# A spectral graph kernel: products accumulated in PSUM, three narrow Sturm rounds, and 22 pairs beside the reflection steps

### What is the reference?

```python
def layer0(h, adj, W1, W2, W3):            # W1 256x512, W2 512x1024, W3 1024x256
    weighting = adj * adj
    h = relu(weighting @ (h @ W1))
    h = relu(weighting @ (h @ W2))
    return weighting @ (h @ W3)

def layer1(h, A, W1, b1, W2, b2):          # W1 256x128, W2 128x256
    deg = A.sum(0) + A.sum(1) - diagonal(A)
    L_norm = rsqrt(deg)[:, None] * (diag(deg) - A) * rsqrt(deg)[None, :]
    _, U = eigh(L_norm)
    out = relu((U.T @ h) @ W1 + b1) @ W2 + b2
    return U @ out

x = x + layer0(relu(layernorm(x)), adj, ...)
x = x + layer1(relu(layernorm(x)), adj, ...)
```

### Which lines change?

Sturm rounds: three of 7 points (14 wide) take the place of two of 20 (40 wide); the interval then shrinks by 8 x 8 x 8 = 512 where it shrank by 21 x 21 = 441. One more pair, 22 in place of 21, is done beside the steps. P6 is accumulated in the bank that holds P1, P3 on P5, P7 on P6 and P4 on P7, and the seven products are made in another order; 6 GpSimd additions for a pair are left of 14, and 6 relu passes of 8, as P4's copy to SBUF applies its relu. The points where TensorE serves VectorE within pairs 30 and 31 stay. The diff, without the bookkeeping of the placement:

```diff
@@ -13,8 +13,8 @@
 NB = N // P
 LAST = N - 2
 C0 = 16
-KS = 20
-ROUNDS = 2
+KS = 7
+ROUNDS = 3
 REFINE = 2
 ROUNDS_OF = 16
 TWO_WAY = P // ROUNDS_OF
...
@@ -222,8 +223,8 @@
         GROUPS = [(n, n + 1, 11, 0.54) for n in range(8)]
-        GROUPS += [(8, 10, 12, 0.54), (10, 11, 12, 0.54), (11, 12, 13, 0.54), (12, 16, 12, 0.54), (16, 20, 14, 0.54),
-                   (20, 21, 13, 0.54)]
+        GROUPS += [(8, 10, 12, 0.54), (10, 11, 12, 0.54), (11, 12, 12, 0.54), (12, 20, 12, 0.54), (20, 21, 11, 0.54),
+                   (21, 22, 11, 0.54)]
         WITH_STEPS = GROUPS[-1][1]
         FIRST_STEP = [sum((b - a) * n for a, b, n, _ in GROUPS[:g]) for g in range(len(GROUPS))]
@@ -249,7 +250,7 @@
                 for m in range(2 if st == "hid" else SIZE[st])]
         SEVEN_FROM = 0
-        PRODUCTS = [(p, half) for p in ("P1", "P6", "P5", "P7", "P3", "P4", "P2") for half in range(2)]
+        PRODUCTS = [(p, half) for p in ("P1", "P5", "P6", "P3", "P7", "P2", "P4") for half in range(2)]
         UNITS7 = [("agg", j, 0) for j in range(2)] + [("hid", j, q) for j in range(2) for q in range(NB)]
         UNITS7 += [("agg2", j, q) for q in range(H1B // 2) for j in range(2)]
         UNITS7 += [(p, half, 0) for p, half in PRODUCTS]
@@ -306,11 +307,10 @@
         S_TURNS = [(n, half) for half in range(2) for n in (1, 2, 3, 4)]
-        ADDS = [(name, half) for name in ("U2", "U4") for half in range(2)]
-        ADDS += [(name, half) for half in range(2) for name in ("U3", "C22")]
-        ADDS += [(name, half) for name in ("C12", "C21", "C11") for half in range(2)]
-        LAST_OF = {"U2": "P6", "C11": "P2", "U4": "P5", "U3": "P7", "C22": "P7", "C12": "P3", "C21": "P4"}
-        FINS = [(name, half) for name in ("C22", "C12", "C21", "C11") for half in range(2)]
+        ADDS = [(name, half) for name in ("C12", "C22", "C11") for half in range(2)]
+        LAST_OF = {"C12": "P3", "C22": "P7", "C11": "P2"}
+        ONTO = {"P6": "P1", "P3": "P5", "P7": "P6", "P4": "P7"}
+        FINS = ADDS
         ADD_AT = {a: n for n, a in enumerate(ADDS)}
         FIN_AT = {a: n for n, a in enumerate(FINS)}
...
@@ -518,15 +516,10 @@
             def add_products(pair, n):
                 name, half = ADDS[n]
-                p1, u2, p5 = kept("P1", half), kept("P6", half), kept("P5", half)
-                c11, c12, c21, c22 = (hid2_block(c, half) for c in ("C11", "C12", "C21", "C22"))
-                dst, a, b = {"U2": (u2, p1, u2), "C11": (c11, p1, c11), "U4": (p5, u2, p5), "U3": (u2, u2, c22),
-                             "C22": (c22, p5, c22), "C12": (c12, p5, c12), "C21": (c21, u2, c21)}[name]
-                after = {"U2": None, "C11": None, "U4": "U2", "U3": "U4", "C22": "U3", "C12": "U4", "C21": "U3"}[name]
+                block_ = hid2_block(name, half)
+                other = kept({"C12": "P6", "C22": "P5", "C11": "P1"}[name], half)
                 pool.wait_ge(evac, done7(pair) + AT7[LAST_OF[name], half, 0] + 3)
-                if after:
-                    pool.wait_ge(added, len(ADDS) * pair - len(ADDS) * SEVEN_FROM + ADD_AT[after, half] + 1)
-                pool.tensor_tensor(dst, a, b, ALU.add).then_inc(added, 1)
+                pool.tensor_tensor(block_, other, block_, ALU.add).then_inc(added, 1)
             for j in range(2):
                 ln_minus_mean(0, j)
@@ -579,15 +572,13 @@
                 for n in range(1, 5):
                     sum_of_moving(pair, n)
+                if more:
+                    for j in range(2):
+                        ln_minus_mean(pair + 1, j)
+                    for j in range(2):
+                        ln_scale(pair + 1, j)
                 for n in range(len(ADDS)):
-                    if more and n == 0:
-                        for j in range(2):
-                            ln_minus_mean(pair + 1, j)
-                    if more and n == 2:
-                        ln_scale(pair + 1, 0)
                     add_products(pair, n)
-                if more:
-                    ln_scale(pair + 1, 1)
             with pool.Fori(WITH_STEPS, PAIRS - 1) as t:
                 strassen_sums(t, True)
@@ -675,7 +666,7 @@
                 if (stage, j) == ("P7", 0):
                     act.wait_ge(turn_s, 4 * pair - 4 * SEVEN_FROM + 4)
                 act.activation(dst.rearrange("p a n -> p (a n)"), ring[i % 4][:, :],
-                               ACT.Relu if stage == "hid" else ACT.Copy).then_inc(evac, 1)
+                               ACT.Relu if stage in ("hid", "P4") else ACT.Copy).then_inc(evac, 1)
             def finish(pair, n):
@@ -765,7 +756,7 @@
                     ins.then_inc(h2_ready, 1)
             LN_AFTER = {0: [(0, 0)], 1: [(0, 1)], 3: [(1, 0)], 4: [(1, 1)], 6: [(2, 0)]}
-            FINS_AFTER = {9: [0], 10: [1], 12: [2, 3], 13: [4, 5, 6, 7]}
+            FINS_AFTER = {8: [0], 9: [1], 10: [2], 11: [3], 13: [4, 5]}
             def pair_body(pair, more, joins=False, norms=False):
                 for f, (i, part, parts) in enumerate(FRAGS7):
@@ -1146,7 +1137,7 @@
                                               step[:, 0:1], lo[:, :].unsqueeze(2).to_broadcast([P, NB, KS]),
                                               ALU.mult, ALU.add))
                 sturm_counts(points[:, :, :].rearrange("p a c -> p (a c)"), NB * KS, ps[2])
-                link(dve.tensor_tensor(below_j[:, :, :], cnt[:, :].rearrange("p (a c) -> p a c", a=NB),
+                link(dve.tensor_tensor(below_j[:, :, :], cnt[:, 0:NB * KS].rearrange("p (a c) -> p a c", a=NB),
                                        index[:, :].unsqueeze(2).to_broadcast([P, NB, KS]), ALU.is_le))
                 link(dve.tensor_reduce(found[:, :], below_j[:, :, :], AX.X, ALU.add))
                 link(dve.scalar_tensor_tensor(lo[:, :], found[:, :], step[:, 0:1], lo[:, :], ALU.mult, ALU.add))
@@ -1416,7 +1407,7 @@
                     return sum([group(half[c], [(w2[:, d, P * (2 * q + c):P * (2 * q + c) + P], agg2T[:, j, d, :])
                                                 for d in range(H1B)]) for c in range(2)], [])
                 if stage == "g3":
-                    order = ((0, 1, 4, 5, 2, 3, 6, 7), (2, 3, 6, 7, 0, 1, 4, 5))[j] if seven_ else range(H2B)
+                    order = (0, 1, 4, 5, 2, 3, 6, 7) if seven_ else range(H2B)
                     return sum([group(half[m], [(hid2T[:, j, d, P * m:P * m + P], w3[:, d, :]) for d in order])
                                 for m in range(NB)], [])
                 if stage[0] == "P":
@@ -1425,8 +1416,8 @@
                                    "P3": (weight_sum(j, 4), b22), "P4": (w2_block(j, 1, 1), moving_sum(4)),
                                    "P5": (weight_sum(j, 1), moving_sum(1)), "P6": (weight_sum(j, 2), moving_sum(2)),
                                    "P7": (weight_sum(j, 3), moving_sum(3))}[stage]
-                    return sum([group(half[c], [(left[:, d, P * c:P * c + P], right[:, d, :]) for d in range(2)])
-                                for c in range(2)], [])
+                    return [(half[c], left[:, d, P * c:P * c + P], right[:, d, :],
+                             stage not in ONTO and (c, d) == (0, 0), d == 1) for c in range(2) for d in range(2)]
                 return sum([group(half[m], [(weightT[:, b, P * m:P * m + P], g3[:, j, b, :]) for b in range(NB)])
                             for m in range(NB)], [])
@@ -1473,12 +1464,14 @@
                 stage, j, _ = UNITS7[i]
                 if first == 0:
                     unit_waits7(pair, i)
-                if stage == "g3" and first in (0, 4):
-                    block_ = (("C11", "C21"), ("C22", "C12"))[j][first // 4]
+                if stage == "g3" and (j, first) == (0, 4):
+                    pe.wait_ge(evac, done7(pair) + AT7["P4", 1, 0] + 3)
+                elif stage == "g3" and first in (0, 4):
+                    block_ = (("C11",), ("C12", "C22"))[j][first // 4]
                     pe.wait_ge(fin, len(FINS) * pair - len(FINS) * SEVEN_FROM + FIN_AT[block_, 1] + 1)
                 mms = unit_matmuls(i, True)
                 for dst, a, b, start, stop in mms[first:last]:
-                    ins = pe.matmul(dst, a, b, start=start, stop=stop)
+                    ins = pe.matmul(dst, a, b, start=start, stop=stop, skip_group_check=stage[0] == "P")
                 if last == len(mms):
                     ins.then_inc(unit, 1)
```

More of the change, by code:

```diff
@@ L110, in gnn_spectral_kernel @@
         points = sb("points", [P, NB, KS])
-        negs = sb("negs", [P, ROUNDS_OF * 2 * NB * KS])
-        meet = sb("meet", [P, 3, NB * KS])
-        cnt = sb("cnt", [P, NB * KS])
+        widest = max(C0, NB * KS)
+        negs = sb("negs", [P, ROUNDS_OF * 2 * widest])
+        meet = sb("meet", [P, 3, widest])
+        cnt = sb("cnt", [P, widest])
         below_j = sb("below_j", [P, NB, KS])
@@ L349, in placed @@
             g3_first, g3_second = AT7["g3", 1, 0], AT7["g3", 0, 0]
-            limit = {"C11": first[g3_second, 0], "C22": first[g3_first, 0], "C12": first[g3_first, 4],
```

(7 more changed lines are left out.)

### Where does the old version spend its time?

How to read it: one execution, slowest core, us unless ns; L and a number is a source line. 1 busy time by engine, 2 the same in 40 slices (tenths; PEclk the granted TensorE clock), 3 DMA queues, 4 the chain that set the end, 5 groups by cost and what they waited for, 6 DMA issues and landing times.

```text
span 2315.7 us, 43479 instructions
## 1 busy us (share of the span) xinstructions
PE 2285.6 (99%) x11050; PEld 1884.1 (81%) x11050; DVE 2018.1 (87%) x10266; ACT 1098.8 (47%) x2581; POOL 1102.6 (48%) x1780
## 2 busy tenths in 40 slices
PE   7999999999999999999999999999999999999999
PEld 5777888787787788887777788888888888899998
DVE  8999999999999888878888889799999998467776
ACT  5445555555555444445444444444444444245554
POOL 6345545544444555455544464445555445243332
PEclk9999999999999999999999999999999999999999
DMA  2000000000000000000000000000000001024443
GB/s 103 28 28 28 19 19 28 28 28 25 22 28 28 28 20 18 28 27 28 28 28 28 19 29 28 28 10 28 27 27 27 28 28 37 19 67 130 135 132 108
DMA packets 90018, 89.95 MB, mean 39 GB/s; under 512 B 5376, under 2 KB 89088, under 8 KB 89856
## 3 DMA queue, kind: packets, MB, share of 16 engines
q1 hardware_dynamic: 89856, 88.23, 12.0%
HBM read 54.66 MB, written 33.55 MB: 38 GB/s over the span
## 4 chain that ended last, share of the span: by engine, by line
PE 83%; DVE 12%; ACT 2%; issue 2%; POOL 0%; DMA 0%; SPq 0%; POOLq 0%; DVEq 0%
PE ps L1481 68%; PE ps L1660 10%; PE ps L1393 3%; DVE A L895 2%; DVE A L899 1%; PE ps L1670 1%; ACT squares L624 1%; DVE xrow_sb L904 1%; PE ps L1607 1%; DVE qn L929 1%; ACT root_s L626 1%; DVE prods L932 1%; DVE sc L913 1%; DVE sc L916 1%; DVE qcol L918 1%
## 5 line engine op out<-in xcount | busy, mean ns | idle before, releaser
L1481 PE MATMUL ps<-w,hid2T 128*128 128x256 f32 x2048 | 465.9, 379 | 0.0
L1481 PEld LDWEIGHTS ps<-w,hid2T 128*128 128x128 f32 x2048 | 379.9, 190 | 49.8
L471 POOL COPY Eb<-sc 128x1 f32<-128x1 f32 (+1 forms) x254 | 47.2, 186 | 529.6 <-DVE v L920 297.2
L1481 PE MATMUL ps<-agg2T,w 128*128 128x256 f32 x1024 | 239.0, 379 | 0.0
L1481 PE MATMUL ps<-hid2T,xin 128*128 128x256 f32 x1024 | 235.8, 379 | 0.0
L1481 PE MATMUL ps<-weightT,hid 128*128 128x256 f32 x1024 | 235.6, 379 | 0.0
L1481 PE MATMUL ps<-w,aggT 128*128 128x512 f32 x512 | 231.8, 592 | 0.0
L1481 PEld LDWEIGHTS ps<-weightT,hid 128*128 128x128 f32 x1024 | 190.1, 191 | 35.2 <-issue 13.1
L1092 DVE RECIPROCAL ps<-ahead 128x40 f32<-128x40 f32 (+1 forms) x768 | 218.0, 329 | 0.1
L1481 PEld LDWEIGHTS ps<-agg2T,w 128*128 128x128 f32 x1024 | 190.2, 190 | 25.3
L1481 PEld LDWEIGHTS ps<-hid2T,xin 128*128 128x128 f32 x1024 | 189.3, 190 | 24.6
(11 more groups left out here) (370 smaller groups left out, 5547.7 us busy)
## 6 DMA issues: line engine op xcount, KB each, us to landing
xl<-in_x_dram SPq DMA_DIRECT2D x64, 256.0 KB, 2.9
xr<-in_x_dram SPq DMA_DIRECT2D x64, 256.0 KB, 2.9
x_dram<-xr SPq DMA_DIRECT2D x64, 256.0 KB, 2.3
xin<-x_dram SPq DMA_DIRECT2D x64, 256.0 KB, 2.8
out_dram<-xin SPq DMA_DIRECT2D x64, 256.0 KB, 2.1
w<-in_L_gnn_W_dram SPq DMA_DIRECT2D x1, 2048.0 KB, 10.6
w<-in_L_gnn_W_dram SPq DMA_DIRECT2D x1, 1024.0 KB, 12.2
w<-in_L_gnn_W_dram SPq DMA_DIRECT2D x1, 512.0 KB, 5.9
```

Source lines behind the costliest of these rows:

```text
L471: pool.tensor_copy(Eb[:, bass.ds(k, 1)], sc[:, 4:5])
L1481: ins = pe.matmul(dst, a, b, start=start, stop=stop)
```

### What were the times without the change?

| | |
|---|---|
| time, median of 3 (lowest, highest) | 2318.28 us (2315.64, 2318.72) |
| profiled execution, span | 2315.7 us |
| TensorE matmuls busy | 2285.6 us (99%) |
| VectorE busy | 2018.1 us (87%) |
| ScalarE busy | 1098.8 us (47%) |
| GpSimd busy | 1102.6 us (48%) |
| chain that ended last, by engine | PE 83%, DVE 12%, ACT 2%, issue 2% |

### What was predicted before the run?

TensorE was taken to bound both stretches, until it waits for VectorE's z: chain 56 us later, rounds 21 us shorter, standstill some 36 us. 2318.3 - 2 + 36 = 2352, less 3: 2349 us, 8 in 10 between 2333 and 2359.

### Faster or slower?

Slower: a run takes 0.6% more time than it did.

The changed kernel takes 2332.28 us (median of 4, 2331.43 to 2332.85) against 2317.9 us of the kernel before: ratio 1.006, 95% interval 1.0048 to 1.0073. It is slower by 14.4 us. The profiled execution has a span of 2331.1 us against 2315.7 us, 15.4 us more.

The account below looks back on a forecast made before the run.

Parts of the forecast that it names:

- almost no slack: VectorE delivers z to TensorE only just in time, then waits 1.8 us for the turned z: slack about 1.3 us.
- the price of a 14-wide round: Sturm rounds on VectorE: from 151 us at 40 wide and 96.7 us at 16, 93 to 94 us at 14.
- the saving by thinner steps: Stretch of pairs beside the steps: thinner steps save 2 us elsewhere, so the 22nd pair lengthens it by about 56.5 us.
- GpSimd's additions taken to be off the path: PSUM accumulation takes 8 of 14 GpSimd adds out of a pair, off the path, since TensorE doesn't wait for them.
- The rounds: Sturm rounds on VectorE: three 14 wide cost 281 us against 302 us for the old ones, 21 us less.
- The start of the chain: End of the steps: the 22nd pair makes VectorE start its chain 56 us later.
- a pair beside 14 steps: TensorE beside 14 one-block steps: 284 instructions at the window's rate take 62.6 us, against 58.6 us for a pair alone.
- bound by TensorE: Pairs alone (58.6 us) and beside 14 one-block steps (62.6 us): TensorE has no gap and sets the pace in both.
- steps that wait less behind ScalarE and GpSimd: Steps: less waiting behind these two engines takes 3 us off the sum of 2352 us.
- 2 us earlier where it wants z: TensorE reaches the point where it wants z at about 1957.5 us, against z owed at 1959.65 us before.
- ScalarE's blocking wait for the norm: Last pair but one: this wait shows the same gap as TensorE's standstill of some 36 us, a little earlier.
- the strongest counter-case: Two-block steps: VectorE works faster, ends the steps over 35 us sooner, kernel about 2308 us; chance of faster 0.11.

### Why the kernel got slower, and where the prediction was wrong

**The cause.** The 22nd pair beside the Householder steps makes the kernel slower, because VectorE's chain starts later by more than the narrow Sturm rounds save. VectorE leaves the steps 50.0 us later (1412.5 against 1362.5 us), its narrower rounds take 264.6 in place of 301.0 us, and the norm of z is reduced at 1952.7 in place of 1940.3 us. TensorE stands still for 22.2 us in pair 30. With 21 pairs beside the steps and the rest of the change kept, the kernel took 2316.12 us, 0.9989 of the kernel before, without the standstill; with 22 pairs and one round left out it took 2307.12 us. The span adds up: 12.4 us by which the norm is late, and 2.9 us because TensorE comes back at the lower clock (the 80 matmul instructions behind the standstill took 20.39 us, against 17.53 us in a run with a wait of 1.9 us in that place), 15.3 us of the 15.4 us measured. Differences of up to half a us in other places cancel in that sum.

**Right: direction and main mechanism.** The forecast was that TensorE's work stays, that VectorE's chain starts a pair later while TensorE reaches the place where it wants z at nearly the same time, and that the rounds save too little. TensorE's busy time changed by 2.6 us in 2285.6, and the loss is one wait for VectorE. That the kernel before had almost no slack there (the forecast read 1.3 us from the wait for the turned z) was right too: the new products alone, with 21 pairs and the old rounds, made TensorE arrive a little sooner, and it waited 1.9 us for the norm. Their time was that of the kernel before (1.0001).

**Wrong: the size.** 2349 us was forecast, within 2333 to 2359; measured were 2332.28 us. The norm was to be late by 35 us and was by 12.4. Two terms of the sum were mis-sized, the price of a 14-wide round and the saving by thinner steps; behind the first stands a step that failed as a mechanism, GpSimd's additions taken to be off the path.

*The rounds: 21 us forecast, 36.4 us measured.* The price of a 14-wide round, 93 to 94 us, was drawn as a line through a pass of 16 and a round of 40 columns. It was 88.2 us. The line's point at 16 was what misled: that pass took 96.7 to 96.8 us in both kernels with the old additions and 92.0 us with the new products. Drawn through 92.0 us and the 149.6 us of a 40-wide round with the new products, the same line gives 87.2 us for 14 columns, 1.0 us under the measured price. The prediction had called GpSimd's additions off the path. They are off TensorE's path, but they slow VectorE, and unevenly: with the old products back, the 16-wide pass took 4.8 us more, a 14-wide round 2.1 us more (90.3 us) and a 40-wide round 0.9 us more (150.5 us). Over three 14-wide rounds that is 6 us directly, and some 10 us came in because the line carried the slowest case over to them. The rows show the slowing itself: three additions of 128 x 512 on VectorE took 1.64 us each beside a GpSimd addition and 0.69 us without one. The Trainium skill says in "GPSIMD Engine Reference", section "Specifications", that GpSimd's SBUF interfaces are shared with VectorE, with contention for VectorE instructions that have two SBUF inputs or run in a 2-port perf mode; for two inputs the trace agrees, 1.64 against 0.69 us. Why the cost differs between the passes was not tested.

*The start of the chain: 56 us later forecast, 50.0 us measured.* The forecast took a pair alone, 58.6 us, and 2 us off for thinner steps. The extra pair, with steps beside it, took 61.1 us, and the thinner steps saved about 11 us: 8.2 us in four pairs that went from 14 steps to 12, 2.0 us in one that went from 13 to 12, 0.9 us in one that went from 13 to 11. The forecast had priced a pair beside 14 steps at 62.6 us by the instruction rate of a window from 1000 to 1150 us, which mixes pairs with 12 steps (up to 1045 us) and with 14, and starts and ends in the middle of a pair. By the starts of single pairs, those with 14 steps took 63.2 to 63.8 us and those with 12 took 61.4 to 61.5 us. The additions have no part in it: with the new products and the old grouping the four took 63.1 to 63.7 us. The two extra steps have four transposes, 0.11 us each by the chain, or 0.44 us; the other 1.6 us or so are read as stretches in which TensorE waits for the step's vectors. The waits of TensorE's weight loads in pair 17, in the kernel before, from 1110 to 1172 us:

```profile
PEld ps L1393 <- DVE col L1007: 3.0, 7, 0.6
...
PEld ps L1393 <- DVE qcol L985: 2.6, 10, 0.3
```

and in the changed kernel, from 1106 to 1167 us:

```profile
PEld ps L1384 <- DVE qcol L976: 0.6, 2, 0.3
PEld ps L1384 <- DVE col L998: 0.2, 1, 0.2
```

5.6 us against 0.8 us. A matmul row shows PE as busy for 61.83 of 62 us in the kernel before; the weight loads show the gaps. So the "bound by TensorE" of the prediction held for pairs with 12 steps and not for those with 14.

*Smaller terms.* The forecast took 3 us off for steps that wait less behind ScalarE and GpSimd. No such gain was there: with the new products and 21 pairs the steps ended at 1362.9 us (three rounds of 7) and 1363.9 us (two of 20), against 1362.5 us before. TensorE was to be 2 us earlier where it wants z; it ended pair 29, the one before, 10.5 us earlier (1906.6 against 1917.1 us). That makes the standstill longer, 22.2 us for a norm that is 12.4 us late, but costs no time. Making z took 1.8 us less than before, for which the forecast had no term.

*Two effects that cancel.* The 16-wide pass gained 4.7 us and the forecast had no gain there; the wait for the turned counts took it back (13.3 us grew to 18.1 us), since TensorE does them after two whole pairs, however early VectorE is.

*Where TensorE stops.* The forecast named ScalarE's blocking wait for the norm as the same gap a little earlier. It is there that TensorE stopped, and not at the turning of z: ScalarE, which works in order, blocked at the root of the norm with the copies of P1 behind it. Taking the root 12 copies later brought the span down by 3.8 us. The expected 7 to 9 us were not had, as GpSimd's additions, which then went on, made VectorE reach the norm 3.8 us later.

**What the strongest counter-case got right.** It said that with less GpSimd and ScalarE work beside it VectorE works faster and ends the steps far sooner. VectorE does work faster, but in the Sturm passes, by 1 to 5 us each, and not in the steps: the first 11 pairs end at 735.4 us in the changed kernel and at 734.6 us in the kernel before.

**The clock.** The granted clock fell from 1.00 to 0.50 (2.4 to 1.2 GHz) in the standstill and was full again about 6 us after it. "TensorE: Matmul & The Clock Gate" in the Trainium skill, section "What's actually happening", names these two levels, idle for the lower and busy for the higher; the trace agrees, with 0.50 from 1940 to 1954 us and 1.00 from 1962 us on. The forecast had no term for it. It cost 2.9 us.

### What carries over to other kernels?

When work is moved from after a serial chain to before its end, shift the whole chain in a table of landmarks, on both engines: what the receiving engine saves must cover the full length of what was moved, here 50 us, and where no slack is left, every us short of it is a us of the kernel. Price stages from the times of single repetitions, not from a window that mixes two kinds of them, and where matmul rows look full, read the waits of the weight loads. An engine off the critical path can still slow the one that is on it: look at one operation's shortest and longest time, and at what ran beside the long one. A price drawn from a stage that was slowed in this way carries the slowing over to the stage that is forecast.

### What did the runs show of the hardware?

- A VectorE addition of two 128 x 512 fp32 tiles takes 0.69 us alone and 1.64 us beside a GpSimd addition of two tiles. An operation with one input of 128 x 256 (TENSOR_SCALAR) took 1.30 us beside such an addition and 0.29 us without; a reduction of 128 x 512 beside one kept its 0.69 us, and the reciprocals of 16 columns kept a mean of 234 to 236 ns with many additions or few beside them.
- A standstill of TensorE in one place lets VectorE go faster, since GpSimd runs dry (0 us busy from 1932 to 1954 us): moving the place of the wait cost VectorE 3.8 us.
- After a standstill of 22.2 us TensorE worked at 1.2 GHz for about 6 us, at a price of 2.9 us.
